# 16-bit pairs for the destination one-hots of a graph layer's gathered edges

**Profile.** The page is one execution under the profiler, slowest core; times in us unless marked ns, Lnnn a source line. Parts: engine busy times, 40 slices in busy tenths (PEclk is TensorE's granted clock), DMA queues, the critical chain, the costliest instruction groups (busy, mean ns, idle before and its releaser), DMA issues.

```text
span 1150.2 us, 31217 instructions
## 1 busy us (share of the span) xinstructions
PE 928.0 (81%) x13028; PEld 813.0 (71%) x13028; DVE 722.5 (63%) x1531; ACT 473.2 (41%) x1339; POOL 723.7 (63%) x683
## 2 busy tenths in 40 slices
PE   3366630488898998998998989989979989998893
PEld 2355530377787787887887878878868878887782
DVE  8999999634455664665566555546646655666333
ACT  6799966323233333333333333333323333333211
POOL 4300000577777777777777777777777777777730
PEclk9975555589999999999999999999999999999997
DMA  9100007554555555555555555556555555555530
GB/s 316 41 2 2 1 2 258 169 145 140 158 150 156 164 165 154 148 164 165 155 162 161 153 148 164 167 144 169 163 155 158 162 165 153 159 164 161 147 108 20
DMA packets 70166, 162.13 MB, mean 141 GB/s; under 512 B 12518, under 2 KB 38180, under 8 KB 70020
## 3 DMA queue, kind: packets, MB, share of 16 engines
q0 software_dynamic: 42192, 129.41, 40.1%
q1 hardware_dynamic: 27828, 30.67, 8.0%
HBM read 144.00 MB, written 16.03 MB: 139 GB/s over the span
## 4 chain that ended last, share of the span: by engine, by line
POOL 55%; issue 19%; DVE 13%; PE 9%; DMA 3%; ACT 0%; POOLq 0%; DVEq 0%; ACTq 0%
POOL y_rows L681 55%; PE g_ps L814 4%; DVE hi_hot L329 4%; DVE lo_hot L338 3%; DVE xs L420 2%; DMA y_rows<-y_parts,idx_tab 2%; PE emb_ps L852 2%; PE grp_ps L776 1%; DVE yp L406 1%; PE win_ps L795 1%; DMA yp<-in_spans_dram,widx 1%; DVE yp L305 1%; PE hist_ps L510 1%; DMA y_parts<-yp 0%; DVE yp L412 0%
## 5 line engine op out<-in xcount | busy, mean ns | idle before, releaser
L681 POOL DMA_INDIRECT y_rows<-y_parts,idx_tab x648 | 699.6, 1080 | 202.4 <-issue 195.0
L814 PE MATMUL g_ps<-yp,counts 128*128 128x256 bf16 (+1 forms) x4263 | 558.5, 277 | 0.0
L710 ACT CAST counts<-win_ps 128x392 f16<-128x392 f32 x464 | 224.4, 485 | 585.9 <-PE win_ps L795 581.8
L814 PEld LDWEIGHTS g_ps<-yp,counts 128*128 128x128 f16 x4263 | 398.2, 99 | 50.4
L795 PE MATMUL win_ps<-key_hot,lo_hot 128*128 128x98 f16 x1856 | 164.1, 212 | 49.2 <-DVE lo_hot L924 47.6
L924 DVE TENSOR_TENSOR key_hot<-iota_h,pairs 128x1568 f16<-128x1568 f16 x116 | 113.1, 975 | 138.8 <-PE win_ps L795 130.8
L776 PE MATMUL grp_ps<-hot,y_rows 128*128 128x48 bf16 x3888 | 116.1, 186 | 77.0 <-DMA y_rows<-y_parts,idx_tab 76.8
L795 PEld LDWEIGHTS win_ps<-key_hot,lo_hot 128*128 128x128 f16 x1856 | 126.9, 100 | 69.5 <-DVE lo_hot L924 48.9
L776 PEld LDWEIGHTS grp_ps<-hot,y_rows 128*128 128x128 bf16 x3888 | 109.5, 97 | 92.6 <-DMA y_rows<-y_parts,idx_tab 91.1
L924 DVE TENSOR_TENSOR lo_hot<-iota_h,pairs 128x2048 f16<-128x2048 f16 x116 | 141.4, 1219 | 0.0
L445 ACT ACTIVATE yp<-iota_b,half_lo 128x128 bf16<-128x128 bf16 x416 | 122.3, 406 | 0.8 <-PE step_ps L510 0.8
(11 more groups left out here) (123 smaller groups left out, 678.8 us busy)
## 6 DMA issues: line engine op xcount, KB each, us to landing
y_rows<-y_parts,idx_tab POOLq DMA_INDIRECT x648
y_parts<-yp SPq DMA_DIRECT2D x6, 1344.0 KB, 5.1
xs<-in_x_dram SPq DMA_DIRECT2D x1, 6144.0 KB
xb<-in_x_dram SPq DMA_DIRECT2D x48, 128.0 KB
out_dram<-o_sb SPq DMA_DIRECT2D x48, 128.0 KB, 2.9
src_i<-in_src_t_dram SPq DMA_DIRECT2D x1, 784.0 KB, 4.7
y_parts<-yp SPq DMA_DIRECT2D x1, 768.0 KB, 4.3
y_parts<-yp SPq DMA_DIRECT2D x1, 576.0 KB, 5.5
```

What stands on the lines that cost most here:

```text
L681: nc.gpsimd.indirect_dma_start(out=y_rows[:, g % RING, t, :], out_offset=None, in_=y_dram[:, :], in_offset=bass.IndirectOffsetOnAxis(ap=id ...
L710: nc.scalar.copy(counts[:, c % 2, :, i * WN:(i + 1) * WN], win_ps[:, i % 2, 0:KEYS].rearrange("p (d s) -> p s d", s=BLOCKS)).then_inc(s_cn ...
L814: last = nc.tensor.matmul(g_ps[:, c % 2, 0:n], counts[:, c % 2, s, :], yp_1[:, s, m * D:m * D + n], start=(s == 0 and m == PARTS - 1), sto ...
```

**Starting point.**

- median of the runs shown: 1150.34 us
- the profiled execution's own time: 1152.09 us
- its span, first to last instruction: 1150.2 us
- mean granted TensorE clock: 0.905 of full speed
- busy: TensorE, VectorE, GpSimd, ScalarE: 81%, 63%, 63%, 41% of the span

**Reference program.**

```python
out_deg = max(segment_sum(1, src), 1);  in_cnt = segment_sum(1, dst)
t1  = x @ W1
msg = t1[src] + x[src] * x[dst] @ W2
msg = msg / (sqrt(out_deg[src]) * sqrt(out_deg[dst]))
agg = segment_sum(msg, dst)
e = where(in_cnt > 0, t1 + agg, 0) + b
e = leaky_relu(e, 0.01);  e = e / max(norm(e), 1e-12)
out = layernorm(x + e)
```

**Modification.**

`rel` gets a last dimension of two: each relative destination is stored twice side by side, by running line 351's subtraction once for each copy. The compare of line 881 takes the f16 iota `iota_h`, which is there already, in place of the f32 `iota_f`, and reads both operands in pairs of two 16-bit elements, in the same form as line 924. `hot` keeps its type, bf16, and its shape. The copy to `iota_f` and its tile are gone.

```diff
-        iota_f = sb("iota_f", [P, W], F32)
...
-        rel = sb("rel", [P, GT], F16)
+        rel = sb("rel", [P, GT, 2], F16)
...
-                    nc.vector.tensor_copy(iota_f[:, :], iota_i[:, 0:W])
...
-                        nc.vector.tensor_tensor(rel[:, :].rearrange("p (g t) -> p g t", t=TILES),
-                                                dst_f[:, :].rearrange("p (g t) -> p g t", t=TILES),
-                                                base_ps[:, 0:GT // TILES].unsqueeze(2)
-                                                .to_broadcast([P, GT // TILES, TILES]), ALU.subtract)
+                        for k in range(2):
+                            nc.vector.tensor_tensor(rel[:, :, k].rearrange("p (g t) -> p g t", t=TILES),
+                                                    dst_f[:, :].rearrange("p (g t) -> p g t", t=TILES),
+                                                    base_ps[:, 0:GT // TILES].unsqueeze(2)
+                                                    .to_broadcast([P, GT // TILES, TILES]), ALU.subtract)
...
-                        nc.vector.tensor_tensor(hot[:, g % 2, :, :],
-                                                iota_f[:, 0:W].unsqueeze(1).to_broadcast([P, TILES, W]),
-                                                rel[:, g * TILES:(g + 1) * TILES].unsqueeze(2)
-                                                .to_broadcast([P, TILES, W]), ALU.is_equal).then_inc(s_hot, 1)
+                        nc.vector.tensor_tensor(
+                            hot[:, g % 2, :, :].rearrange("p t (c two) -> p t c two", two=2),
+                            iota_h[:, 0:W].rearrange("p (c two) -> p c two", two=2).unsqueeze(1)
+                            .to_broadcast([P, TILES, W // 2, 2]),
+                            rel[:, g * TILES:(g + 1) * TILES, :].unsqueeze(2).to_broadcast([P, TILES, W // 2, 2]),
+                            ALU.is_equal).then_inc(s_hot, 1)
```

**Predicted.** GpSimd's gathers, lengthened 86.6 us mainly by VectorE compares of two SBUF operands, set the pace. -5.6 + 0.76 - 0.10 = -4.9 us, from the 1150.34 us median to 1145.4 us; range 1140.6 to 1151.6 us.

**After the run.** Faster: a run takes 0.7% less time than it did.

The changed kernel took 1143.14 us (median of 5 runs, 1139.16 to 1145.15), the kernel before 1150.34 us (median of 5, 1147.59 to 1154.11). The ratio is 0.993, with a 95% interval of 0.991 to 0.995: 0.7% faster, against 0.4% forecast (1145.4 us). The profiled execution of the changed kernel took 1143.14 us, with a span of 1141.3 us.

The account below looks back on a forecast made before the run.

Parts of the forecast that it names:

- The length of the hot compare: Line 881, gather stage: from 0.551 to 0.37 us, a cut of 0.18 us, 81 times.
- that rival: Line 881: mixed f16 and bf16 types do not run packed, compare stays 0.55 us; 1151.0 us, chance 0.10.
- The 5.6 us off the hot compare's holds: Gather stage: 32 gathers held by line 881, thirty held 0.16 instead of 0.34 us; bounds 0 and 10.9 us.
- The tie to key_hot's end: Gather stage: key_hot's end releases a gather, which needs the resource again 1.25 us later, when the hot compare has just begun.
- Does the stream keep them?: Gather stage: whether the 5.6 us survive shifted phases at line 924's compare pairs; full saving kept 0.52, 1145.4 us.
- the 3.5 us of scatter named there: Line 924's holds: 115 compare pairs with phases drawn anew, about 0.33 us spread each, scatter by 3.5 us.
- the 694 that the prediction named as a sign: Line 681: GpSimd's busy time near 694 us, with the median gather still 0.946 us, would show the prediction right.
- The rival in which the placements take the saving back: Gather stage: earlier gathers are held longer by placements, only 2.2 us kept; 1148.8 us, chance 0.26.
- The first block: First 209 us, VectorE: one more subtraction, +0.76 us, less the iota copy, -0.10 us; +0.66 us.
- The term of the second subtraction: First block, line 351: one more subtraction of 672 elements, on the path, +0.76 us, bounded by 0.4 and 1.1.
- The copy of line 315: First block: the f32 iota copy goes, taken to be on the path ahead of the index DMA, -0.10 us.
- New holds by the 16-bit form: Rival at line 881: the 16-bit compare holds gathers where the f32 did not; 1155.0 us, chance 0.02.

Follow-up runs that it names:

- e_split4: The changed kernel with each compare of a placement (key_hot, lo_hot) cut in four; 1102.11 us, ratio to before 0.957.
- e_split8: The changed kernel with each compare of a placement (key_hot, lo_hot) cut in eight; 1257.64 us, ratio to before 1.091.
- e_filler: The changed kernel with a memset of 184 bf16 elements, without SBUF input, behind each hot compare; 1145.35 us, ratio to before 0.995.
- e_scalar: The kernel before with the hot compare as eight one-tile compares against one value per partition, rel stored once in f32; 1146.42 us, ratio 0.996.
- e_unpaired: The kernel before with the f16 iota, rel stored once (no pairs) and the iota_f copy gone; 1152.02 us, ratio 1.000.
- e_lo8_wait: The changed kernel with only lo_hot cut in eight, each slice waiting by semaphore for the one before; 1104.64 us, ratio to before 0.960.

**Why the prediction was right, point by point.**

- **The bound.** GpSimd's gather stream sets the gather stage, and TensorE follows. Right: in each profile the stream is the gathers' free time, 197 us of gaps and the holds, and the time follows it, from e_split4 (848.3 us) to e_split8 (997.3 us).
- **The length of the hot compare.** 0.37 us forecast from the slope of other compares, 0.351 measured. The estimate by the Trainium skill's page VectorE: DVE Perf Modes, section "The perf-mode tier table" with that page's fixed 150 cycles (0.356 us), was the nearer; the straight line through 800 and 1568 elements of other lines was 0.02 us off. The mixed types run in pairs, so that rival falls. (The old compare was not quite the f32 pair that the prediction calls it: iota_f was f32, rel f16.)
- **The 5.6 us off the hot compare's holds.** Measured 5.7 to 5.8 us, 10.9 less 5.2 (5.1 us of what is left in 33 gathers at the same 0.21 us). The tie to key_hot's end was shown by the exchange of the two compares.
- **Does the stream keep them?** Yes: 9.9 us, more than 5.6. The holds by key_hot and lo_hot came out at 63.2 us and not 65.7, others 1.7 us less; both are within the 3.5 us of scatter named there, and no run shows a cause. That these 4.2 us fell on the side of the gain is luck, as far as the runs tell, and so GpSimd's busy time at line 681 went to 689.7 us, below the 694 that the prediction named as a sign. e_filler, with the same hot compare, has 2.1 us more of them. The rival in which the placements take the saving back falls for this pair of kernels. The scatter itself was set too small: e_scalar's 7 us more by lo_hot, and e_unpaired's stream, 7 us shorter with the same compare, are twice as much.
- **The first block.** +0.66 us forecast, and the first gather came 1.34 us later. The term of the second subtraction was right to 0.07 us (0.83 us). The copy of line 315 gave 0.06 us at the wait of 22.44 (now 22.38) and nothing behind it: the tables start at 27.85 us in both kernels, since the compare of line 336 at 26.20 us is held up by TensorE's histogram (in e_unpaired, where VectorE is there earlier, it waits 0.85 us for it and starts at 26.20 as well). So that the copy is on the path was wrong. What failed beside it is that lines 344 and 356 were taken as unchanged: the prediction looked for contention with GpSimd's DMAs in the gather stage only, and some 0.35 us came of it in the first block.
- **New holds by the 16-bit form.** None: 34 gathers are held by it, 32 were. What the Trainium skill's page SBUF — State Buffer, section "SBUF: two separate sides", says of a VectorE op with two SBUF inputs fits the single compares in every trace here, and e_scalar, where the compare has one tensor input, shows the other side of it. The page says that the loser is blocked until the instruction is over; e_split8 and the gather of 11.57 us in e_split4 show more than that, gathers blocked through a row of instructions.
- **The sum.** -4.9 us forecast and -7.2 us measured between medians. The profiled executions went down 8.95 us (1152.09 to 1143.14), and there the terms can be compared: the first block cost 0.7 us more than forecast, the placements' holds with the rest fell by 4.2 us and were taken as zero, the tail gave 0.3 us and the hot compare 0.2 more. In all that is 4.0 us more than forecast in the profiles and 2.3 us more in the medians; the profiled execution of before lay 1.75 us over its median, that of the changed kernel on it. The mechanism of the forecast holds; how near the number came is in part chance.

**What to carry to other kernels.**

Where GpSimd issues indirect DMAs without a pause and is the bound, price each VectorE instruction with two SBUF operands by how long it can hold a gather, not by how busy VectorE is. As an estimate, take half its length times the share of gathers that meet it, and look for gathers tied to its end by their own period. Keep these instructions short, and leave them room between one another by a semaphore, since a gather that misses the first gap between back-to-back ones can be shut out for the whole row: nearly all were that met lo_hot's slices of 0.28 us first, and one was for 11.6 us at 0.36 to 0.42. Where four cuts without waits will do, the waits aren't needed: e_split4 took 1102.1 us, e_lo8_wait 1104.6. The order of two such instructions can be worth more than the change of a type: here 0.7% for the change, 1.9% with the exchange, and 4% for cuts that make VectorE busier.

**What the runs showed of the hardware that I had not expected.**

A waiting gather got in at 59 of 61 boundaries between compares of about 1 us, at 106 of 152 between slices of 0.36 to 0.42 us, and at 47 of 827 between slices of 0.25 to 0.28 us. With 0.03 us of room between slices of 0.29 us it got in at 31 of 31. The shares for the short slices are not chances of a single try: a gather got in at the first boundary that it met or, with hardly an exception, not before the row was over. Each next instruction starts 0.07 to 0.09 us ahead of the end of the one before; why nearly all gathers get in at the first boundary at 0.36 us and more, two thirds between slices of 0.25 us and hardly any between slices of 0.28 us is not settled by these runs, and the length alone doesn't order them.

It goes the other way too: a VectorE instruction that started 0.53 us into an indirect DMA took 0.75 us in place of 0.50, and one that started 0.64 to 0.66 us into one took 0.30 to 0.33 in place of 0.18.

The mean granted TensorE clock is 0.912 of full speed in the changed kernel's profile and 0.872 in e_split8's, where TensorE waits 144.2 us for rows instead of 73.9.
